# Earlier adjacency sums on VectorE and a one-column first power on GpSimd in a two-layer graph network kernel

## Chip, cores and metric

The kernel runs on one Trainium2 chip, on all 8 cores; each core holds two of the 16 graphs and nothing is exchanged between cores. The metric is the device time of the slowest core in microseconds, as the median over runs.

## Reference

Every graph has 512 nodes with 256 features and a dense adjacency matrix `adj` (512 x 512, with a self loop weight). Layer 0 is a normalised graph convolution, layer 1 is an attention-like diffusion; each is added to its input and layer-normalised.

```python
Ah = A + eye                                  # layer 0
dh = rsqrt(sum(Ah, axis=-1))                  # one factor for each node
out = relu(dh[:, None] * Ah * dh[None, :] @ (X @ kernel) + bias)
x1 = layernorm(x + out)
...                                           # layer 1
e = leaky_relu(sj[None, :] + si[:, None] + ab)
t = A * exp(e); t = t / (sum(t, axis=-1) + 1e-12)
H = (x1 @ W0 + b0) + t @ (x1 @ W1 + ...) + t @ t @ (x1 @ W2 ...)
y = layernorm(x1 + relu(H))
```

Only layer 0 is touched by the change: the degree sums, the factor `dh`, and the residual and layer norm behind the first convolution of graph 0.

## The kernel before, in words

Each engine has one hand-written program, executed in order; engines meet only through semaphores (`wait_ge`, `then_inc`). Nodes are cut into NB = 4 blocks of 128. The two graphs of a core (g = 0 and g = 1, "first" and "second" graph below) are interleaved by hand.

SyncE (L199) queues the loads in this order: the turned features of both graphs, `adj` of graph 0 in two halves of 512 KB, two small tensors, `adj` of graph 1 in two halves, then the weights of layer 1.

TensorE first runs warm-up products, then the feature products of both graphs. Then, for graph 0: `degrees(0, ...)` (L257), products with a matrix of ones that sum the columns of `adj` over the partitions; `unturn_x` (L268), which turns the features back for the residual; `aggregate(0, i)` (L290), the product of adjacency block row i with the scaled features, four steps j of two matmuls each. `aggregate(0, 0)` waits for the scaled features of block j before each step. The order around the change is: `aggregate(0, 0)`, `aggregate(0, 1)`, `unturn_x(0, 2)`, `aggregate(0, 2)`, `degrees(1, 0, 1)` (L397), `unturn_x(0, 3)`, `aggregate(0, 3)`, `unturn_x(1, 0)`, `unturn_x(1, 1)`, `aggregate(1, 0)` (L402), `aggregate(1, 1)`, `turn_x1(0, ...)` and so on. `degrees(1, 0, 1)` is one product over a tile in which VectorE has summed all four blocks of graph 1's adjacency: it waits for the third count of `blocks_summed[1]`.

VectorE makes that tile: `sum_pair(1, 0)` and `sum_pair(1, 1)` (L614) each add two blocks of one half of `adj`, and `sum_pairs(1)` (L619) adds the two results. `pick_degrees(g)` (L606) reads the degrees out of PSUM, one 128-wide instruction and one accumulator read for each of four columns. For each block of graph 0 it makes `make_h0` (L624: scale by `dh`, add bias), `make_r0` (L630: relu, add the residual), `row_stats`, `moments`, and for a pair of blocks `add_eps`.

GpSimd adds the self loop to the diagonal blocks (`add_loop`, L893), takes degrees to the power -1/2 (`root_degrees(g, i)`, L887, two columns at a time, called twice for each graph), and turns the variances into `rstd` (`root`, L899) and into `shift` (`make_shift`, L904). Its order around the change: four `add_loop(0, j)`, `root_degrees(0, 0)`, `root_degrees(0, 2)`, four `add_loop(1, j)`, `root(0, 0, 0, 2)`, `make_shift(0, 0, 0, 2)`, `root_degrees(1, 0)`, `root_degrees(1, 2)`, then splits of weights.

ScalarE scales the feature products by `dh` (`scale_xk`, L440): four times for graph 0, then a split of weights (`high_w2s`), `norm_x1(0, 0)`, `norm_x1(0, 1)` (L500, they wait for `shift`), and only then four times for graph 1, which `aggregate(1, 0)` waits for; behind these stand `high_w10` and the first split of the turned x1 (`high_x1t(0, 0)`, L447).

Of the kernel before, what the change touches and what calls it, by code (L numbers as in the profile page):

```python
# [24 lines left out]
ALU = mybir.AluOpType  # L25
# [11 lines left out]

def graph_layers(nc, x, x_t, adj_t, kern, bias, w2, w1, w0, wv_t, small, bk, out):
    G, _, NB, F = x.shape
    N = NB * P  # L40
    FB = F // P
# [15 lines left out]
    with ExitStack() as ctx:  # L57
        def sb(name, shape, dt=F32):
            return ctx.enter_context(nc.sbuf_tensor(name, shape, dt))
# [4 lines left out]
        def per_graph(make, name, *shape_dt):  # L64
            return [make(f"{name}_{g}", *shape_dt) for g in range(GRAPHS)]
# [16 lines left out]
        minus_half = sb("minus_half", [P, NB])  # L82
# [26 lines left out]
        deg1, dh = per_graph(sb, "deg1", [P, NB]), per_graph(sb, "dh", [P, NB])  # L109
# [38 lines left out]
        deg1_done, dh_done = per_graph(sem, "deg1_done"), per_graph(sem, "dh_done")  # L148
# [34 lines left out]
        def agg_ps(g, i):  # L183
            return bank[AGG_BANKS[g][i]][:, 0:F]
# [13 lines left out]
        @block.sync  # L198
        def _(sp):  # L199
            def load_at(g):  # L200
                for h in range(NB // 2):
                    sp.dma_start(at[g][:, 2 * h:2 * h + 2, :], adj_t[g, :, 2 * h:2 * h + 2, :]).then_inc(ld_at[g][h], 16)

            for f in range(FB):
                sp.dma_start(xt[0][:, f, :], x_t[0, :, f, :]).then_inc(ld_xt0[f], 16)
            sp.dma_start(xt[1][:, :, :], x_t[1]).then_inc(ld_xt1, 16)
            load_at(0)
            sp.dma_start(wv_t_raw, wv_t).then_inc(ld_wv, 16)
            sp.dma_start(bias0[:, :], bias.partition_broadcast(P)).then_inc(ld_bias0, 16)
            load_at(1)  # L210
            sp.dma_start(w2s_raw[:, :, 0:F], w2).then_inc(ld_w2, 16)
            sp.dma_start(w10_raw[:, :, 0:F], w1).then_inc(ld_w10, 16)
            sp.dma_start(w10_raw[:, :, F:2 * F], w0).then_inc(ld_w10, 16)
            sp.dma_start(bk_rep[:, :, :], bk.partition_broadcast(P)).then_inc(ld_bk, 16)

            sp.wait_ge(out_done[0], NB)
            sp.dma_start(out[0], y[0][:, :, :]).then_inc(stored, 16)
            for i in range(NB):
                if i < 2:
                    sp.wait_ge(out_done[1], i + 1)  # L220
                else:
                    sp.wait_ge(last_out_done, i - 1)
                sp.dma_start(out[1][:, i, :], y[1][:, i, :]).then_inc(stored, 16)
            sp.wait_ge(stored, 16 * (1 + NB))
# [366 lines left out]
        def _(dve):  # L591
# [14 lines left out]
            def pick_degrees(g):  # L606

                dve.wait_ge(deg_done[g], 1)
                dve.wait_ge(const_done, 5)
                for i in range(NB):  # L610
                    dve.tensor_tensor_reduce(deg_terms[:, i, :], bank[DEG_BANK][:, rows(i)], ident[:, :], 1.0, 1.0,
                                             ALU.mult, ALU.add, deg1[g][:, i:i + 1]).then_inc(deg1_done[g], 1)

            def sum_pair(g, h):  # L614
                dve.wait_ge(ld_at[g][h], 16)
                dve.tensor_tensor(block_sum[g][h], at[g][:, 2 * h, :], at[g][:, 2 * h + 1, :], ALU.add)\
                   .then_inc(blocks_summed[g], 1)

            def sum_pairs(g):  # L619
                dve.wait_ge(blocks_summed[g], 2)  # L620
                dve.tensor_tensor(block_sum[g][0], block_sum[g][0], block_sum[g][1], ALU.add)\  # L621
                   .then_inc(blocks_summed[g], 1)

            def make_h0(g, i):  # L624
                dve.wait_ge(agg_done[g], i + 1)
                dve.wait_ge(ld_bias0, 16)
                dve.scalar_tensor_tensor(r0[g][:, i, :], agg_ps(g, i), dh[g][:, i:i + 1], bias0[:, :], ALU.mult,  # L627
                                         ALU.add).then_inc(h0_done[g], 1)

            def make_r0(g, i):  # L630
                dve.wait_ge(h0_done[g], i + 1)
                dve.scalar_tensor_tensor(r0[g][:, i, :], r0[g][:, i, :], 0.0, x_ps(g, i), ALU.max, ALU.add)\  # L632
                   .then_inc(r0_done[g], 1)

            def row_stats(layer, g, i):
                src, ready = (r0[g], r0_done[g]) if layer == 0 else (r1[g], r1_done[g])
                dve.wait_ge(ready, i + 1)
                dve.bn_stats(stats[layer][g][:, i, :], src[:, i, :]).then_inc(stat_done[layer][g], 1)  # L638

            def moments(layer, g, i):  # L640
                dve.wait_ge(stat_done[layer][g], i + 1)
                dve.bn_aggr(mean_var[layer][g][:, i, :], stats[layer][g][:, i, :]).then_inc(moment_done[layer][g], 1)
# [73 lines left out]
            def take_score_weights():  # L716

                dve.wait_ge(score_w_done, 1)
                dve.tensor_copy(w2s_raw[:, :, F:NE],
                                bank[SCORE_W_BANK][:, 0:2 * FB].rearrange("p (f c) -> p f c", f=FB))\  # L720
                   .then_inc(score_w_taken, 1)
                dve.tensor_copy(bv_dot[:, :], bank[SCORE_W_BANK][:, 2 * FB:2 * FB + 2]).then_inc(score_w_taken, 1)
# [23 lines left out]
            sum_pair(0, 1)  # L746
            pick_degrees(0)
            take_score_weights()
            make_h0(0, 0)
            make_r0(0, 0)  # L750
            sum_pair(1, 0)
            make_h0(0, 1)
            make_r0(0, 1)
            row_stats(0, 0, 0)
            row_stats(0, 0, 1)
            sum_pair(1, 1)
            sum_pairs(1)
            moments(0, 0, 0)
            moments(0, 0, 1)
            add_eps(0, 0, 0, 2)  # L760
# [123 lines left out]

        @block.gpsimd
        def _(pool):
            def root_degrees(g, i):  # L887
                pool.wait_ge(const_done, 5)
                pool.wait_ge(deg1_done[g], i + 2)
                pool.tensor_tensor(dh[g][:, i:i + 2], deg1[g][:, i:i + 2], minus_half[:, 0:2], ALU.pow)\  # L890
                    .then_inc(dh_done[g], 2)

            def add_loop(g, j):  # L893
                pool.wait_ge(const_done, 5)
                pool.wait_ge(ld_at[g][j // 2], 16)
                pool.tensor_tensor(diag[g][:, j, :], at[g][:, j, rows(j)], ident[:, :], ALU.add)\  # L896
                    .then_inc(loop_added[g], 1)
# [6 lines left out]
            def make_shift(layer, g, i, n):  # L904

                pool.wait_ge(rstd_done[layer][g], i + n)
                for k in range(i, i + n):
                    pool.tensor_scalar(shift[layer][g][:, k:k + 1], mean_var[layer][g][:, k:k + 1, 0],  # L908
                                       rstd[layer][g][:, k:k + 1], -1.0, ALU.mult, ALU.mult)\
                        .then_inc(shift_done[layer][g], 1)  # L910
# [17 lines left out]
            def low_w2s():  # L928
                pool.wait_ge(w2s_hi_done, 1)
                pool.tensor_tensor(w2s_lo[:, :, :], w2s_raw, w2s_hi[:, :, :].bitcast(F32), ALU.subtract)\  # L930
                    .then_inc(w2s_lo_done, 1)
# [19 lines left out]
            set_constants()  # L951
            for j in range(NB):
                add_loop(0, j)
            root_degrees(0, 0)
            root_degrees(0, 2)
            for j in range(NB):
                add_loop(1, j)
            root(0, 0, 0, 2)
            make_shift(0, 0, 0, 2)
            root_degrees(1, 0)  # L960
            root_degrees(1, 2)
            low_w2s()
            root(0, 0, 2, 2)
            make_shift(0, 0, 2, 2)
# [75 lines left out]
```

## Time and profile before

| what | value |
|---|---|
| time of three runs | 85.91 us median (85.08 to 86.09) |
| time of the profiled execution | 85.71 us |
| its span on core 0, the slowest | 83.9 us (other cores 82.5 to 83.5) |
| outside the span | 1.8 us |
| TensorE busy | 73.7 us, 88% of the span |
| VectorE, ScalarE, GpSimd busy | 56.8, 40.9, 33.8 us |
| granted TensorE clock on core 0 | 0.995 of full speed |

The profile is one execution on the slowest core, taken by the hardware profiler. A timeline row gives the start, the time from the first start to the last end of a merged group, the engine, the source line, the operation with output and inputs, and the count; square brackets hold idle time of the engine just before it and what ended that. All starts are in microseconds from the start of the span.

### The profile page before, as it was taken

To read this page: it belongs to the slowest core of one execution; us is meant where nothing else is said; L and a number is where in the kernel's file an instruction comes from. 1 tells how busy PE (TensorE), PEld (TensorE's weight loads), DVE (VectorE), ACT (ScalarE), POOL (GpSimd) and SP (SyncE) were. 2 spreads that over 40 slices of the span, in tenths; PEclk is the share of its full clock that TensorE was granted. 3 is DMA by queue.
4 is the path that set the end of the run, shared out by engine and by line. 5 is a ranking of instruction groups with operands and counts; after the bars stand their busy time and mean duration, and the time that the engine had idled before them with its cause. 6 is when DMAs were issued, how large, how long until landed. Compare 5 with 4: busy or idle time off the path is not lost.

```text
span 83.9 us, 1458 instructions; the slowest of 8 cores (82.5 to 83.9 us)
## 1 busy us (share of the span) xinstructions
PE 73.7 (88%) x472; PEld 65.8 (78%) x472; DVE 56.8 (68%) x180; ACT 40.9 (49%) x83; POOL 33.8 (40%) x63
## 2 busy tenths in 40 slices
PE   3996599979949999999999999999999999999400
PEld 2785598678827889899688998899999999999300
DVE  2060475414896823999933679958999889999960
ACT  2410530070204926305799999999927340225220
POOL 4000009276008959722531340030630195966450
PEclk9999999999999999999999999999999999999997
DMA  1969989995100000000000000000000000000643
GB/s 18 308 90 231 189 330 349 300 335 191 42 0 0 4 0 0 0 0 0 0 0 12 4 0 0 0 0 0 8 0 0 0 0 0 0 12 0 250 149 101
DMA packets 3272, 6.13 MB, mean 73 GB/s; under 512 B 448, under 2 KB 1856, under 8 KB 3264
## 3 DMA queue, kind: packets, MB, share of 16 engines
q1 hardware_dynamic: 2976, 5.77, 22.7%
q10 hardware_dynamic: 288, 0.27, 1.0%
q8 instruction: 4, 0.07, 0.3%
q14 instruction: 4, 0.03, 0.1%
HBM read 4.98 MB, written 1.05 MB: 72 GB/s over the span
## 4 chain that ended last, share of the span: by engine, by line
PE 65%; DVE 14%; DMA 9%; issue 4%; ACT 2%; POOL 2%; POOLq 1%; SPq 0%; DVEq 0%; ACTq 0%
PE bank L231 14%; PE bank L233 14%; PE bank L232 14%; PE bank L297 11%; DMA xt<-in_x_t 9%; PE bank L263 3%; DVE r L627 3%; DVE r L632 3%; PE bank L242 2%; PE bank L247 2%; PE bank L308 2%; DVE stats L638 2%; PE bank L252 2%; POOL dh L890 1%; DVE y L621 1%
## 5 line engine op out<-in xcount | busy, mean ns | idle before, releaser
L901 POOL TENSOR_TENSOR rstd<-var_eps,minus_half 128x1 f32<-128x1 f32 (+1 forms) x12 | 7.3, 608 | 13.2 <-DVE var_eps L646 13.1
L915 POOL TENSOR_TENSOR u<-u,bias 128x256 f32<-128x256 f32 x8 | 6.4, 805 | 14.3 <-ACT u L457 14.2
L297 PE MATMUL bank<-u,at 128*128 128x256 f32 x48 | 12.0, 379 | 0.0
L297 PEld LDWEIGHTS bank<-u,at 128*128 128x128 f32 x48 | 8.8, 190 | 1.0
L233 PE MATMUL bank<-r_hi,m_lo 128*128 128x256 f32 x32 | 9.1, 283 | 0.0
L232 PE MATMUL bank<-r_lo,m_hi 128*128 128x256 f32 x32 | 9.1, 283 | 0.0
L231 PE MATMUL bank<-r_hi,m_hi 128*128 128x256 f32 x32 | 9.0, 283 | 0.0
L231 PE MATMUL bank<-v_hi,m_hi 128*128 128x258 f32 x32 | 9.0, 283 | 0.0
L233 PE MATMUL bank<-v_hi,m_lo 128*128 128x258 f32 x32 | 9.0, 281 | 0.0
L896 POOL TENSOR_TENSOR r<-at,ident 128x128 f32<-128x128 f32 x8 | 4.3, 563 | 11.6 <-DMA at<-in_adj_t 11.6
L232 PE MATMUL bank<-v_lo,m_hi 128*128 128x256 f32 x32 | 9.0, 280 | 0.0
L502 ACT ACTIVATE x<-r,shift,rstd 128x256 f32<-128x256 f32 x8 | 4.4, 592 | 8.0 <-POOL shift L908 8.0
L671 DVE TENSOR_TENSOR at<-at,e_exp 128x512 f32<-128x512 f32 x8 | 5.5, 688 | 3.6 <-ACT e_exp L479 3.6
L497 ACT ACTIVATE y<-r,shift,rstd 128x256 f32<-128x256 f32 x6 | 3.4, 596 | 8.1 <-POOL shift L908 8.1
L638 DVE BATCH_NORM_STATS2 stats<-r 128x6 f32<-128x256 f32 x16 | 6.6, 424 | 0.1
L231 PE MATMUL bank<-w_hi,t_hi 128*128 128x512 f32 x16 | 6.6, 413 | 0.0
L232 PE MATMUL bank<-w_lo,t_hi 128*128 128x512 f32 x16 | 6.3, 396 | 0.0
L233 PE MATMUL bank<-w_hi,t_lo 128*128 128x512 f32 x16 | 6.3, 392 | 0.0
L675 DVE TENSOR_TENSOR m_lo<-at,m_hi 128x512 fp32r<-128x512 f32 x8 | 6.2, 800 | 0.1
L380 PE MATMUL bank<-warm_up 128*128 128x512 f32 x14 | 4.9, 517 | 1.4 <-DVE warm_up L732 1.4
L231 PEld LDWEIGHTS bank<-r_hi,m_hi 128*128 128x128 f32 x32 | 6.1, 192 | 0.0
L233 PEld LDWEIGHTS bank<-r_hi,m_lo 128*128 128x128 f32 x32 | 6.1, 192 | 0.0
(92 smaller groups left out, 200.3 us busy)
## 6 DMA issues: line engine op xcount, KB each, us to landing
at<-in_adj_t SPq DMA_DIRECT2D x4, 512.0 KB, 11.4
xt<-in_x_t SPq DMA_DIRECT2D x2, 256.0 KB, 5.2
xt<-in_x_t SPq DMA_DIRECT2D x1, 512.0 KB, 8.5
e_leaky<-in_w SPq DMA_DIRECT2D x2, 256.0 KB, 11.1
out<-y SPq DMA_DIRECT2D x1, 512.0 KB, 2.9
out<-y SPq DMA_DIRECT2D x4, 128.0 KB, 2.2
bk_rep<-in_bk SPq DMA_DIRECT2D x1, 384.0 KB, 12.3
kern_raw<-in_kern ACTq DMA_DIRECT2D x1, 256.0 KB, 3.5
```

Source lines behind the costliest of these rows:

```text
L231: pe.matmul(dst[:, 0:r_hi.shape[-1]], l_hi, r_hi, start=(start and n == 0), stop=False)
L232: pe.matmul(dst[:, 0:r_lo.shape[-1]], l_hi, r_lo, start=False, stop=False)
L233: last = pe.matmul(dst[:, 0:r_hi.shape[-1]], l_lo, r_hi, start=False, stop=(stop and n == len(terms) - 1))
L297: last = pe.matmul(agg_ps(g, i), left, xkd[g][:, j, :], start=(j == 0), stop=(j == NB - 1))
L380: pe.matmul(bank[WARM_UP_BANK][:, :], warm_up[:, 0:P], warm_up[:, :], start=True, stop=True)
L502: act.activation(x1[g][:, i, :], r0[g][:, i, :], ACT.Identity, scale=rstd[0][g][:, i:i + 1], bias=shift[0][g][:, i:i + 1]).then_inc(x1_don ...
L638: dve.bn_stats(stats[layer][g][:, i, :], src[:, i, :]).then_inc(stat_done[layer][g], 1)
L671: dve.tensor_tensor(at[g][:, j, :], at[g][:, j, :], e_exp[:, j, :], ALU.mult).then_inc(s_done[g], 1)
L675: dve.tensor_tensor(s_lo[g][:, j, :], at[g][:, j, :], s_hi[g][:, j, :].bitcast(F32), ALU.subtract)\
L896: pool.tensor_tensor(diag[g][:, j, :], at[g][:, j, rows(j)], ident[:, :], ALU.add)\
L901: pool.tensor_tensor(rstd[layer][g][:, i:i + n], var_eps[layer][g][:, i:i + n], minus_half[:, 0:n], ALU.pow).then_inc(rstd_done[layer][g], n)
L915: pool.tensor_tensor(u10[g][:, i, 1, :], u10[g][:, i, 1, :], bias1[:, :], ALU.add)\
```

## The change

On VectorE the three instructions that sum the second graph's adjacency are moved up: `sum_pair(1, 0)` ahead of the first `make_h0`, and `sum_pair(1, 1)` with `sum_pairs(1)` behind the first `make_r0`, ahead of block 1's `make_h0`, `make_r0` and of both `row_stats`. On GpSimd `root_degrees` takes a count: for graph 0 the power is taken of column 0 alone and then of columns 1 to 3 together; for graph 1 it stays at two and two.

```diff
@@ VectorE's program
             take_score_weights()
+            sum_pair(1, 0)
             make_h0(0, 0)
             make_r0(0, 0)
-            sum_pair(1, 0)
+            sum_pair(1, 1)
+            sum_pairs(1)
             make_h0(0, 1)
             make_r0(0, 1)
             row_stats(0, 0, 0)
             row_stats(0, 0, 1)
-            sum_pair(1, 1)
-            sum_pairs(1)
             moments(0, 0, 0)
@@ GpSimd
-            def root_degrees(g, i):
+            def root_degrees(g, i, n):
                 pool.wait_ge(const_done, 5)
-                pool.wait_ge(deg1_done[g], i + 2)
-                pool.tensor_tensor(dh[g][:, i:i + 2], deg1[g][:, i:i + 2], minus_half[:, 0:2], ALU.pow)\
-                    .then_inc(dh_done[g], 2)
+                pool.wait_ge(deg1_done[g], i + n)
+                pool.tensor_tensor(dh[g][:, i:i + n], deg1[g][:, i:i + n], minus_half[:, 0:n], ALU.pow)\
+                    .then_inc(dh_done[g], n)
@@ GpSimd's program
-            root_degrees(0, 0)
-            root_degrees(0, 2)
+            root_degrees(0, 0, 1)
+            root_degrees(0, 1, 3)
...
-            root_degrees(1, 0)
-            root_degrees(1, 2)
+            root_degrees(1, 0, 2)
+            root_degrees(1, 2, 2)
```

## Rows read from the trace of the kernel before

**Rows 1.** TensorE's waits over the span: total us, times, longest.
```profile
PE bank L263 <- DVE y L621: 1.2, 1, 1.2
PE bank L297 <- ACT u L444: 0.5, 1, 0.5
PE bank L308 <- DVE v_lo L660: 0.2, 1, 0.2
```

**Rows 2.** The chain that ended last, 14 to 33 us: start, us, what.
```profile
23.99 0.70 DVE y L621
...
24.82 1.10 PE bank L263 x2
```

**Rows 3.** Timeline of TensorE: the aggregates of both graphs.
```profile
18.03 0.67 PE L297 MATMUL bank<-u,r 128*128 128x256 f32 x2 [0.48 <-ACT u L444]
18.54 1.89 PE L297 MATMUL bank<-u,at 128*128 128x256 f32 x8
...
23.07 0.59 PE L297 MATMUL bank<-u,at 128*128 128x256 f32 x2
...
28.14 0.60 PE L297 MATMUL bank<-u,r 128*128 128x256 f32 x2
```

**Rows 4.** Timeline of VectorE, 16 to 25 us.
```profile
16.13 0.08 DVE L611 DVE_READ_ACCUMULATOR2_ANT deg<- 128x1 f32 x1
...
16.77 0.08 DVE L611 DVE_READ_ACCUMULATOR2_ANT deg<- 128x1 f32 x1
...
20.03 0.48 DVE L627 SCALAR_TENSOR_TENSOR r<-bank,dh,bias 128x256 f32<-128x256 f32 x1 [2.21 <-PE bank L297]
...
20.89 0.69 DVE L616 TENSOR_TENSOR y<-at 128x512 f32<-128x512 f32 x1
...
22.62 0.75 DVE L638 BATCH_NORM_STATS2 stats<-r 128x6 f32<-128x256 f32 x2
23.28 0.68 DVE L616 TENSOR_TENSOR y<-at 128x512 f32<-128x512 f32 x1
23.99 0.69 DVE L621 TENSOR_TENSOR y<-y 128x512 f32<-128x512 f32 x1
24.60 0.24 DVE L642 BATCH_NORM_AGGREGATE mean_var<-stats 128x2 f32<-128x6 f32 x2
```

**Rows 5.** Timeline of GpSimd, 16 to 28 us.
```profile
16.60 1.38 POOL L890 TENSOR_TENSOR dh<-deg,minus_half 128x2 f32<-128x2 f32 x2 [1.58 <-DVE deg L611]
18.47 0.86 POOL L896 TENSOR_TENSOR r<-at,ident 128x128 f32<-128x128 f32 x2 [0.49 <-DMA at<-in_adj_t]
19.75 0.87 POOL L896 TENSOR_TENSOR r<-at,ident 128x128 f32<-128x128 f32 x2 [0.42 <-DMA at<-in_adj_t]
25.25 0.70 POOL L901 TENSOR_TENSOR rstd<-var_eps,minus_half 128x2 f32<-128x2 f32 x1 [4.63 <-DVE var_eps L646]
26.05 0.50 POOL L908 TENSOR_SCALAR shift<-mean_var,rstd 128x1 f32<-128x1 f32 x2
26.64 1.35 POOL L890 TENSOR_TENSOR dh<-deg,minus_half 128x2 f32<-128x2 f32 x2
```

**Rows 6.** Timeline of ScalarE, 17 to 29 us.
```profile
17.41 1.57 ACT L444 ACTIVATE u<-bank,dh 128x256 f32<-128x256 f32 x4 [6.11 <-POOL dh L890]
...
26.36 1.09 ACT L502 ACTIVATE x<-r,shift,rstd 128x256 f32<-128x256 f32 x2 [4.76 <-POOL shift L908]
27.44 1.57 ACT L444 ACTIVATE u<-bank,dh 128x256 f32<-128x256 f32 x4
```

**Rows 7.** GpSimd's groups by form: a power of one column.
```profile
L901 POOL TENSOR_TENSOR rstd<-var_eps,minus_half 128x1 f32<-128x1 f32 x8 | 4.5, 563 | 3.9 <-DVE var_eps L646 3.8
```

**Rows 8.** Core 1, adjacency tile: ns min/median/max, first and last start.
```profile
L616 DVE TENSOR_TENSOR y<-at x4: 672/688/952, 10.1 to 21.6; 128x512 f32<-128x512 f32 x4
```

**Rows 9.** Core 1, timelines of VectorE and GpSimd, 18 to 20 us.
```profile
19.19 0.68 DVE L616 TENSOR_TENSOR y<-at 128x512 f32<-128x512 f32 x1
...
18.42 0.87 POOL L896 TENSOR_TENSOR r<-at,ident 128x128 f32<-128x128 f32 x2 [1.31 <-DMA at<-in_adj_t]
```

## The prediction

> **What bounds the kernel now.** I read TensorE's waits first. Past its start-up TensorE waits three times only: 0.5 us for the first scaled block, 1.2 us for VectorE's sum of the second graph's adjacency, and 0.2 us late in the run [rows 1]. So it sets the end almost everywhere, and a change pays by what it takes out of these gaps. The chain that ended last says the same: it leaves TensorE, passes through the last sum (started 23.99) and comes back at 24.82 with the degree product [rows 2]. The timelines of 16 to 29 us then show what else is close behind.
>
> TensorE could have issued that degree product earlier. The last two matmuls of `aggregate(0, 2)` start at 23.07 [rows 3]; steps lie (1.89 - 0.38) / 7 = 0.215 us apart if the last of eight takes about 0.38 (0.59 less one step, which agrees with itself), so the next slot is 23.07 + 0.43 = 23.50. The product starts 1.32 later.
>
> **The power of graph 0.** The four accumulator reads start at 16.13 to 16.77, 0.21 apart [rows 4]: they end at 16.21, 16.43, 16.64, 16.85. Before, GpSimd starts the power at 16.60 [rows 5], 0.17 behind the second read; the two calls take 1.38, so 0.69 each.
>
> After: column 0 starts at 16.21 + 0.17 = 16.38 and takes 0.56 by the one-column row [rows 7], to 16.94. ScalarE starts 0.11 behind the end of a power (16.60 + 0.70 = 17.30, then 17.41 [rows 6]), so at 17.05, 0.36 earlier than now. TensorE's first step starts 0.62 behind ScalarE (18.03 less 17.41), at 17.67. But its second step needs block 1. Columns 1 to 3 start at 16.85 + 0.17 = 17.02. No row has three columns. One takes 0.56 and two take 0.70, so I take 0.84; the ends are 0.56 (as one column) and 1.38 (two calls of two). With 0.84 the power ends at 17.86, ScalarE starts block 1 at 17.97, and TensorE starts its second step at 18.59. Now that step starts at 18.54 [rows 3]. So the early first step only moves the wait between steps: the price is +0.05 us. With 0.56 it is -0.23, with 1.38 it is +0.59. Blocks 2 and 3 follow at ScalarE's pace, (1.57 - 0.47) / 3 = 0.37, faster than TensorE's 0.43 a step, and don't bind.
>
> On GpSimd the rows show growth with the columns, 0.14 us for one more [rows 5, 7]. The Trainium skill (GPSIMD Engine Reference, section 3.1, elementwise cycle accounting) has about 2.6 cycles an element at 1.2 GHz for a two-input add, and a fixed dispatch ahead of it. If a power went by that rule, a third column would add some 0.002 us, the call would take 0.70, and this term would be -0.09 in place of +0.05, the sum 84.7. The rows say that a power is far dearer by element than the add, so I stay with 0.84.
>
> **The moved sums.** VectorE is idle for 2.21 us ahead of the first `make_h0` at 20.03 [rows 4]. The first half of the second adjacency has landed by 18.47, when GpSimd, which waited for it, starts [rows 5]. So `sum_pair(1, 0)` runs from about 18.4 to 19.1 in that idle time and costs nothing. It then runs beside GpSimd's `add_loop`, which reads the same half. A sum that met that has taken 0.95 in place of 0.69 [rows 8]; it would still end by 19.4, ahead of 20.08. If the cover is gone (half landed after some 19.3), every us later costs one.
>
> The rest, with the +0.05 of above and strides between starts from rows 4:
> - `make_h0(0, 0)` 20.08, and 0.86 later (20.89 - 20.03) `sum_pair(1, 1)` at 20.94; its half had landed by 19.75 [rows 5].
> - `sum_pairs` 0.71 later (23.99 - 23.28) at 21.65, ended at 22.34, well ahead of TensorE's slot.
> - `make_h0(0, 1)` 0.61 later (24.60 - 23.99) at 22.26. Its product ends by about 21.8 (14 steps of 0.215 from 18.59, and the last one's tail), so block 1 is 0.5 us late against now; that is what the move costs.
> - Both statistics at 22.26 + 0.86 = 23.12, moments 0.66 later (23.28 - 22.62) at 23.78. Now the moments start at 24.60: 0.82 earlier. The sum that went into idle time and the small wait ahead of block 1 are gone.
>
> **TensorE's side.** The degree product starts at 23.50 + 0.05 = 23.55, 1.27 earlier than 24.82, and everything queued behind it up to `aggregate(1, 0)` could move by as much, to 28.14 - 1.27 = 26.87. What is late next is the second graph's scaled features:
> - GpSimd's `root` starts 0.65 behind the moments (25.25 - 24.60), at 24.43; `shift` 0.80 later at 25.23; `root_degrees(1, 0)` 0.59 later at 25.82. The degrees don't hold it: the product ends at 23.55 + 1.10 = 24.65, two reads take about 0.5, with GpSimd's 0.17 that is 25.3.
> - ScalarE's `norm_x1` starts 0.31 behind `shift` (26.36 - 26.05), at 25.54, and `scale_xk(1, 0)` 1.08 later at 26.62 [rows 6]. From GpSimd's side it may start 0.81 behind the power (17.41 - 16.60), at 26.63: a tie.
> - 0.62 later TensorE starts `aggregate(1, 0)`: 27.25 in place of 28.14. That is **0.89 us earlier**, with a new wait of 0.38 on ScalarE ahead of it.
>
> After 28.14 TensorE has one wait of 0.2 left [rows 1], and the work it waits for there is fed by its own turned x1, which moves along. GpSimd's splits of weights start behind `root_degrees(1, 2)` and ScalarE's `high_w10` behind the scaling, and both move by some 0.8 too. So the 0.89 should reach the end: 85.71 - 0.89 = 84.82 us against the profiled execution. The median of the runs shown, 85.91, is 0.20 higher; by it the sum is 85.02. I take 84.9 between the two.
>
> **Rivals.**
> - *The power is cheap in columns.* Three columns cost as little as one: -0.23 in place of +0.05 ahead of everything, so 0.28 more, 84.6 us (84.54 from the profiled execution). For it: a call has a large fixed part, 0.56 for one column. Against it: the step from 0.56 to 0.70 is in the rows. Chance 0.15.
> - *The power is dear in columns.* It takes up to 1.38, graph 0's product starts its second step at up to 19.13, and all behind it is 0.54 later than in the forecast: 85.4. No row excludes it, but each known call points lower. Chance 0.08.
> - *The normalisation becomes the bound.* The sums stand ahead of block 1's residual now. If each of the two took 0.95 as in rows 8, moments, `root`, `norm_x1` and the scaling come 0.5 later, TensorE waits 0.9 ahead of `aggregate(1, 0)`, and 85.3 is left. Against it: GpSimd has ended its `add_loop` calls at 20.62 [rows 5] and is idle beside these sums. Chance 0.10.
> - *The loads don't come.* Slower than before: VectorE stands in order at `sum_pair(1, 1)`, and block 1, the moments, the scaling and TensorE stand behind it, where before that sum came at 23.28. On core 0 the half was there 20.94 - 19.75 = 1.19 us ahead, on core 1 19.19 - 18.42 = 0.77 [rows 9]. From 1.19 + 0.89 = 2.1 us of delay on (1.7 on core 1) the change loses; at 3 us late it would be about 86.6 (85.71 + 3 - 1.19 - 0.89). The cores shown differ by parts of a us here, not by two. Chance 0.04.
> - *It doesn't do what it says.* The sums were not what TensorE waited for, and another wait ends at the same time: 85.8. Against it, the degree product starts 0.13 behind the sum's end (23.99 + 0.70) on the chain [rows 2]. Chance 0.05.
>
> **Numbers.** The forecast keeps 0.58 with 84.9. Its own size is uncertain by some 0.3, and single runs of before spread by 1.0. The range 84.2 to 85.7 takes in the cheap and the dear power and the late normalisation, and leaves out mainly the late loads and the far ends. 2% of 85.91 is 1.72 us, about what a measurement of this kernel can tell from no change. Only the cheap power together with a low draw gets there: 0.06. Slower by as much needs loads some 4 us late: 0.02. That leaves 0.92 for within 2%.
>
> **What would show it.** Right: TensorE's 1.2 us wait on the sum is gone, the degree product starts about 1.3 us earlier against the first aggregate, and a wait of about 0.4 on ScalarE's `u` stands ahead of `aggregate(1, 0)`; a three-column power of about 0.84, and a wait between the first and second step of `aggregate(0, 0)`. Wrong: a three-column power far from 0.84, VectorE waiting for the load ahead of a sum, TensorE waiting over 0.7 ahead of `aggregate(1, 0)`, or a new wait behind 28 us that takes the gain back.

## The result and the profile after

The changed kernel takes 85.25 us (median of 20 runs) against 86.0 us before: 0.9926 of the time, 95% interval 0.9897 to 0.9956. That is 0.64 us less (0.38 to 0.89), within 2%; the median lies in the range of 84.2 to 85.7. The medians take in a few slower runs, most of them with a lower granted clock on some cores, and the ratio leaves these out, so it gives 0.64 and not 0.75. The prediction had reckoned with 0.89 less, and its time, 84.9, is 0.35 under the median. The profiled execution took 84.96 us, its slowest core, core 3, 83.2 us.

TensorE's waits on core 3, as in [rows 1]:

```profile
PE bank L297 <- ACT u L444: 0.4, 2, 0.2
PE bank L308 <- DVE v_lo L660: 0.2, 1, 0.2
```

The 1.2 us on VectorE's sum is gone. In its place stand two waits on the scaled features `u`, 0.2 each (idle time is counted from the modelled end of the matmul before). TensorE's timeline shows where, to be held against [rows 3]:

```profile
17.68 0.67 PE L297 MATMUL bank<-u,r 128*128 128x256 f32 x2
18.55 1.99 PE L297 MATMUL bank<-u,at 128*128 128x256 f32 x8 [0.20 <-ACT u L444]
...
23.62 1.02 PE L263 MATMUL bank<-y,ones 128*128 128x512 f32 x2
...
26.43 0.60 PE L276 MATMUL bank<-ident,xt 128*128 128x128 f32 x4
27.27 0.67 PE L297 MATMUL bank<-u,r 128*128 128x256 f32 x2 [0.24 <-ACT u L444]
...
30.80 0.60 PE L308 MATMUL bank<-ident,x 128*128 128x128 f32 x4
```

The first step of graph 0's aggregate comes early (17.68), the second where it was (18.55, before 18.54), and the graph 1 aggregate starts at 27.27 where 27.25 was forecast. This core's degrees were read 0.04 us later than in the profile of before (15.96 against 15.92), so starts compare almost directly. By that clock the degree product (L263) comes 1.24 earlier. VectorE, against [rows 4]:

```profile
18.38 0.69 DVE L616 TENSOR_TENSOR y<-at 128x512 f32<-128x512 f32 x1 [0.52 <-DMA at<-in_adj_t]
20.15 0.48 DVE L627 SCALAR_TENSOR_TENSOR r<-bank,dh,bias 128x256 f32<-128x256 f32 x1 [1.08 <-PE bank L297]
...
21.01 0.68 DVE L616 TENSOR_TENSOR y<-at 128x512 f32<-128x512 f32 x1
21.73 0.69 DVE L621 TENSOR_TENSOR y<-y 128x512 f32<-128x512 f32 x1
22.34 0.48 DVE L627 SCALAR_TENSOR_TENSOR r<-bank,dh,bias 128x256 f32<-128x256 f32 x1
...
23.85 0.30 DVE L642 BATCH_NORM_AGGREGATE mean_var<-stats 128x2 f32<-128x6 f32 x2
```

The first sum lies in the idle time ahead of `make_h0`, held for 0.52 by the load. The prediction had named such a wait as a sign of being wrong. It stands on five of the eight cores here, 0.52 to 0.74 long, and costs nothing: `make_h0` starts 4.18 or 4.19 from the first degree read on all eight, since the idle time covers it. The other two follow `make_r0`, and the moments start at 23.85 where they had started at 24.60. GpSimd and ScalarE, against [rows 5, 6]:

```profile
24.57 0.71 POOL L901 TENSOR_TENSOR rstd<-var_eps,minus_half 128x2 f32<-128x2 f32 x1 [3.78 <-DVE var_eps L646]
25.37 0.50 POOL L908 TENSOR_SCALAR shift<-mean_var,rstd 128x1 f32<-128x1 f32 x2
25.83 1.37 POOL L890 TENSOR_TENSOR dh<-deg,minus_half 128x2 f32<-128x2 f32 x2
```

```profile
17.06 0.47 ACT L444 ACTIVATE u<-bank,dh 128x256 f32<-128x256 f32 x1 [5.80 <-POOL dh L890]
18.02 1.20 ACT L444 ACTIVATE u<-bank,dh 128x256 f32<-128x256 f32 x3 [0.49 <-POOL dh L890]
...
25.67 1.09 ACT L502 ACTIVATE x<-r,shift,rstd 128x256 f32<-128x256 f32 x2 [4.21 <-POOL shift L908]
26.67 1.54 ACT L444 ACTIVATE u<-bank,dh 128x256 f32<-128x256 f32 x4
```

ScalarE waits twice for a power, and the second graph's scaling stands straight behind the two normalisations. By form, the power of three columns took 0.86, of one 0.56:

```profile
L890 POOL TENSOR_TENSOR dh<-deg,minus_half 128x3 f32<-128x3 f32 x1 | 0.9, 862 | 0.1
L890 POOL TENSOR_TENSOR dh<-deg,minus_half 128x1 f32<-128x1 f32 x1 | 0.6, 556 | 1.3 <-DVE deg L611 1.3
```

**A clock for all cores.** The loads arrive at different times on different cores, so I count from the start of VectorE's first degree read of graph 0 (15.92 on core 0 before, 15.96 on core 3 after) to TensorE's first turn of x1 (31.60 and 30.80). Behind that turn nothing depends on the change: from it to the start of the last output normalisation all cores take 49.60 to 49.63 us before and 49.60 to 49.64 after. The turn, in us by core:

| kernel | 0 | 1 | 2 | 3 | 4 | 5 | 6 | 7 |
|---|---|---|---|---|---|---|---|---|
| before | 15.68 | 15.68 | 15.68 | 15.68 | 15.68 | 15.69 | 15.68 | 15.68 |
| changed | 14.84 | 14.83 | 14.83 | 14.84 | 15.04 | 15.12 | 14.97 | 14.84 |
| sums only | 14.89 | 14.90 | 14.75 | 14.76 | 14.76 | 14.75 | 14.75 | 14.75 |
| power only | 15.75 | 15.75 | 15.79 | 15.75 | 15.76 | 15.75 | 15.76 | 15.76 |
| loops late | 14.82 | 14.83 | 14.82 | 14.83 | 14.84 | 14.84 | 14.84 | 14.83 |
| scalings first | 14.36 | 14.36 | 14.36 | 14.35 | 14.36 | 14.99 | 14.36 | 14.47 |
| all | 14.29 | 14.29 | 14.29 | 14.45 | 14.29 | 14.29 | 14.28 | 14.28 |
| all, single powers | 14.11 | 14.08 | 14.43 | 14.07 | 14.60 | 14.43 | 14.08 | 14.51 |
| late load, changed | 15.43 | 18.15 | 17.61 | 17.58 | 18.61 | 14.90 | 17.14 | 16.96 |
| late load, before | 16.35 | 15.69 | 16.10 | 16.29 | 16.64 | 15.68 | 17.84 | 15.69 |

Five cores of the changed kernel gain 0.84 to 0.85, three gain less: 0.64 on core 4, 0.57 on core 5, 0.71 on core 6. Core 5 shows why, first VectorE, then GpSimd:

```profile
20.43 0.98 DVE L616 TENSOR_TENSOR y<-at 128x512 f32<-128x512 f32 x1
21.44 0.69 DVE L621 TENSOR_TENSOR y<-y 128x512 f32<-128x512 f32 x1
```

```profile
19.99 0.86 POOL L896 TENSOR_TENSOR r<-at,ident 128x128 f32<-128x128 f32 x2 [0.73 <-DMA at<-in_adj_t]
```

The second half landed late enough that GpSimd's two self loops, which wait for the same half, run beside VectorE's sum, and that takes 0.98 in place of 0.68. VectorE itself didn't wait for the load. On each of the three cores one of the two sums is longer: 0.89 on core 4, 0.98 on core 5, and 0.83 for `sum_pairs` on core 6. The run *loops late* below tests this reading.

### The profile page after: what moved, and what is told of

It reads as the page before. It is cut to its first block, busy times and chain, and to the rows that moved or that the text cites. A ratio compares the mean times of both kernels' runs of the same rounds, so it can differ in the third digit from the quotient of the medians.

```text
span 83.2 us, 1458 instructions; the slowest of 8 cores (82.1 to 83.2 us)
## 1 busy us (share of the span) xinstructions
PE 74.7 (90%) x472; PEld 66.5 (80%) x472; DVE 57.1 (69%) x180; ACT 40.9 (49%) x83; POOL 34.7 (42%) x63
## 4 chain that ended last, share of the span: by engine, by line
PE 59%; DVE 14%; DMA 9%; issue 5%; ACT 4%; POOL 4%; POOLq 1%; SPq 0%; DVEq 0%; ACTq 0%
PE bank L231 14%; PE bank L233 14%; PE bank L232 14%; DMA xt<-in_x_t 9%; PE bank L297 6%; DVE r L627 3%; DVE r L632 3%; PE bank L263 2%; PE bank L242 2%; PE bank L308 2%; DVE stats L638 2%; POOL dh L890 2%; PE bank L252 2%; PE bank L247 2%; POOL rstd L901 2%
## 5 line engine op out<-in xcount | busy, mean ns | idle before, releaser
L896 POOL TENSOR_TENSOR r<-at,ident 128x128 f32<-128x128 f32 x8 | 5.2, 673 | 10.9 <-DMA at<-in_adj_t 10.8
L380 PE MATMUL bank<-warm_up 128*128 128x512 f32 x14 | 6.0, 610 | 1.4 <-DVE warm_up L732 1.4
L380 PEld LDWEIGHTS bank<-warm_up 128*128 128x128 f32 x14 | 4.4, 320 | 2.6 <-DVE warm_up L732 1.4
L444 ACT ACTIVATE u<-bank,dh 128x256 f32<-128x256 f32 x8 | 3.2, 467 | 6.3 <-POOL dh L890 6.3
```

Source lines behind the costliest of these rows:

```text
L380: pe.matmul(bank[WARM_UP_BANK][:, :], warm_up[:, 0:P], warm_up[:, :], start=True, stop=True)
```

## The experiments

Each is timed against the kernel before on the same chip; the table above has the turns of its profile.

**Sums only.** Graph 0's power back to two and two.

```diff
-            root_degrees(0, 0, 1)
-            root_degrees(0, 1, 3)
+            root_degrees(0, 0, 2)
+            root_degrees(0, 2, 2)
```

> The moved sums stay, the power of graph 0 is again two and two columns. Theory (the sums pay, the one-column power pays nothing): measured from VectorE's first degree read, the first make_h0 comes at 4.11 us as before (4.19 in the changed kernel) and the first turn of x1 at 14.75 to 14.84 (15.68 before, 14.84 in the changed kernel); the time is 0.6 to 0.9 us under before, equal to the changed kernel or 0.07 better. Rival (the early power carries part of the gain): the turn comes at 15.1 or later and the time is 0.3 us above the changed kernel's.

Measured: `make_h0` at 4.11 to 4.12, the turn at 14.75 or 14.76 on six cores and at 14.9 on two; time 0.991 of before (0.9875 to 0.9944). The sums alone carry the whole gain, and without the split power the turn is 0.08 earlier still. The difference in time from the changed kernel can't be resolved. On the two late cores the loads had come late, GpSimd's self loops ran on beside the sums, and `sum_pairs` took 0.83 in place of 0.69.

**Power only.** VectorE's order as before, the powers one and three.

```diff
             take_score_weights()
-            sum_pair(1, 0)
             make_h0(0, 0)
             make_r0(0, 0)
-            sum_pair(1, 1)
-            sum_pairs(1)
+            sum_pair(1, 0)
...
             row_stats(0, 0, 1)
+            sum_pair(1, 1)
+            sum_pairs(1)
```

> The one-column and three-column powers stay, the sums stand where they stood before. Theory: TensorE's first step comes 0.36 us earlier, its second at the old place; make_h0 at 4.19, the turn at 15.68 to 15.76 from the first degree read, TensorE's wait of about 1.2 us on the last sum is back; time within 0.3 us of before. Rival (the early power carries part of the gain): the turn comes at 15.4 or earlier and the time is 0.3 us or more under before.

Measured: 0.9992 of before (0.9965 to 1.002), `make_h0` at 4.18 to 4.19, the turn at 15.75 to 15.79. TensorE's waits on its slowest core:

```profile
PE bank L263 <- DVE y L621: 1.2, 1, 1.2
PE bank L297 <- ACT u L444: 0.2, 1, 0.2
PE bank L308 <- DVE v_lo L660: 0.2, 1, 0.2
```

The 1.2 us on the sum is back. The wait on `u` is 0.2 in place of the 0.5 of [rows 1], yet every core's turn is 0.06 to 0.11 later. The wait was moved from ahead of the first step to between the first and the second: the second step starts 2.59 from the degree read, where it had been 2.62. Behind the wait its group of eight matmuls then takes 1.99 in place of 1.89, so the 0.03 is more than lost. The rival falls.

**Loops late.** The changed kernel with two self loops of graph 1 moved behind its powers, where they are still early enough for TensorE.

```diff
-            for j in range(NB):
-                add_loop(1, j)
+            add_loop(1, 0)
+            add_loop(1, 1)
             root(0, 0, 0, 2)
             make_shift(0, 0, 0, 2)
             root_degrees(1, 0, 2)
             root_degrees(1, 2, 2)
+            add_loop(1, 2)
+            add_loop(1, 3)
```

> The changed kernel with the self loops of the second graph's blocks 2 and 3 added behind root_degrees(1, 2, 2) on GpSimd, so that they no longer run beside VectorE's sums. Theory (on three cores of the changed kernel's profile the turn came 0.13 to 0.28 us late because GpSimd read the same half beside the sums, each of which then took up to 1.0 in place of 0.7): sum_pair(1, 1) to sum_pairs and on takes 0.72 and 0.61 on all cores, the turn comes at 14.84 on all eight, and the time is 0 to 0.2 us under the changed kernel's. Rival (the late load itself held VectorE): some cores still show the turn at 15.0 or later, with a wait on the DMA ahead of sum_pair(1, 1).

Measured: the turn at 14.82 to 14.84 on all eight cores, on two of them although the first half landed so late that `sum_pair(1, 0)` waited 1.3 us for it. No wait on the DMA stands ahead of `sum_pair(1, 1)`. Whether the second half came as late here as on the three cores can be read from the loads themselves. On core 5 (the two loads of the second adjacency: when they were queued, and how long until they landed):

```profile
L202 SPq DMA_DIRECT2D at<-in_adj_t x2: 541/562/582, 4.6 to 5.2; - x2
DMA to landing us min/median/max: 13.4/13.8/14.1
```

The second of them landed at about 19.4, some 4.5 from this core's first degree read at 14.90, and no sum was longer. Over the 24 cores of the changed kernel, sums only and scalings first, the second half landed 4.4 or later on seven, and just these seven lost time in the two later sums; on the others it landed by 4.0. With the two loops out of the way, in this run and in the two below that also move them, it landed at 4.5 to 5.1 on six of 24 cores, and none lost time to GpSimd in these sums. So the loss goes to GpSimd's working beside VectorE, and only on one of the seven (below) to the load as well. The time, 0.9905 (0.9868 to 0.9943), overlaps with the changed kernel's; a gain of up to 0.3 us on some cores is too small for it.

**Scalings first.** In the changed kernel, graph 1's scalings go ahead of graph 0's normalisations, and its powers ahead of `shift`.

```diff
@@ ScalarE
-            norm_x1(0, 0)
-            norm_x1(0, 1)
             for i in range(NB):
                 scale_xk(1, i)
+            norm_x1(0, 0)
+            norm_x1(0, 1)
@@ GpSimd
             root(0, 0, 0, 2)
-            make_shift(0, 0, 0, 2)
             root_degrees(1, 0, 2)
             root_degrees(1, 2, 2)
+            make_shift(0, 0, 0, 2)
```

> The changed kernel with the second graph's powers ahead of shift on GpSimd and its four scalings ahead of the two normalisations on ScalarE. Theory (ahead of aggregate(1, 0) the normalisation's chain is now the bound): TensorE's wait there goes, aggregate(1, 0) comes about 0.4 us earlier against the degree product, the turn at about 14.45 from the first degree read, time some 0.4 us under the changed kernel's. Rival (the next wait ends at the same time: the residual of block 2 for unturn_x(1, 1), or the late normalisation for the turn of x1): TensorE waits elsewhere before the turn and the gain is under 0.15 us.

Measured: 0.9841 of before (0.9807 to 0.9874), the turn at 14.35 or 14.36 on six cores. TensorE on its slowest core:

```profile
26.35 0.60 PE L276 MATMUL bank<-ident,xt 128*128 128x128 f32 x4
26.78 0.60 PE L297 MATMUL bank<-u,r 128*128 128x256 f32 x2
```

There is no wait left ahead of graph 1's aggregate: its first step takes the slot right behind the four turns. In the changed kernel it starts 0.84 behind them (27.27 less 26.43), here 0.43. That is 0.41 for the wait, and 0.07 more because the first two matmuls after a wait take 0.67 and without one 0.60. The next bound of the forecast, the second graph's scaled features behind the normalisation, was the right one, and the rival falls. In time the run is about 0.7 under the changed kernel, where some 0.4 was expected; the intervals don't overlap, but they are too wide to tell 0.7 from the 0.48 of the profile. This run also shows the loads rival once. On core 5 VectorE:

```profile
20.53 0.69 DVE L616 TENSOR_TENSOR y<-at 128x512 f32<-128x512 f32 x1 [0.53 <-DMA at<-in_adj_t]
21.26 0.83 DVE L621 TENSOR_TENSOR y<-y 128x512 f32<-128x512 f32 x1
```

It waited 0.53 for the half, the final sum ran beside GpSimd, and the turn there came at 14.99.

**All, and all with single powers.** Sums moved, loops late, scalings first; graph 0's power two and two, or four calls of one column:

```diff
-            root_degrees(0, 0, 2)
-            root_degrees(0, 2, 2)
+            for i in range(NB):
+                root_degrees(0, i, 1)
```

> Moved sums, two and two columns for graph 0's power, the self loops of blocks 2 and 3 late, and the second graph's powers and scalings first. Theory (each of the four acts on a wait of its own): make_h0 at 4.11 us from the first degree read, the turn at about 14.28 on every core whose second half doesn't land behind 4.97; time 0 to 0.2 us under the run with the scalings first (84.4 to 84.6). Rival (without the early power or with GpSimd's order changed a new wait appears): the turn at 14.5 or later on most cores.

> As the run before, but graph 0's power in four calls of one column. Theory (0.55 us a call, ends about 1.02, 1.57, 2.11, 2.66 us behind the first degree read's start, and TensorE's four steps of the first aggregate follow them one by one): TensorE's first step at 1.72 to 1.75, make_h0 at about 4.0 to 4.1, the turn at about 14.2; time within 0.1 us of the run with two and two. Rival (a call costs more than 0.55 in a row, 0.66 as between the one-column and the three-column call): the last scaling comes later than with two and two, make_h0 at 4.3 or later and the turn at 14.5.

Measured: 0.9846 (0.9802 to 0.989) and 0.9849 (0.9796 to 0.9902), not to be told from the run with the scalings first alone. In the profile *all* has the turn at 14.28 or 14.29 on seven cores, as expected; on core 3 the first half landed so late that `make_h0` came 0.3 late. Single powers reach 14.07 to 14.11 on four cores, 0.2 earlier than *all*, with `make_h0` at 3.90 or 3.91; on the other four the turn comes at 14.43 to 14.60. On core 4 GpSimd:

```profile
16.66 0.56 POOL L890 TENSOR_TENSOR dh<-deg,minus_half 128x1 f32<-128x1 f32 x1 [1.00 <-DVE deg L611]
17.18 0.55 POOL L890 TENSOR_TENSOR dh<-deg,minus_half 128x1 f32<-128x1 f32 x1
17.70 0.55 POOL L890 TENSOR_TENSOR dh<-deg,minus_half 128x1 f32<-128x1 f32 x1
18.22 1.08 POOL L890 TENSOR_TENSOR dh<-deg,minus_half 128x1 f32<-128x1 f32 x1
```

and VectorE:

```profile
18.20 0.69 DVE L616 TENSOR_TENSOR y<-at 128x512 f32<-128x512 f32 x1
```

The fourth power met `sum_pair(1, 0)` and took 1.08 in place of 0.55. It starts 2.00 or 2.01 from the degree read on all eight cores. The first sum started by 1.98 on the four cores with the late turn, where this power took 0.90 to 1.08, and at 2.16 or later on the other four, where it took 0.55. The rival's numbers came in on these four cores, but not its cause: calls in a row cost 0.52 to 0.55, and only one that starts beside a two-input sum is longer.

**Late load, in the changed kernel and in the kernel before.** SyncE queues the second adjacency behind three weight loads.

```diff
-            load_at(1)
             sp.dma_start(w2s_raw[:, :, 0:F], w2).then_inc(ld_w2, 16)
             sp.dma_start(w10_raw[:, :, 0:F], w1).then_inc(ld_w10, 16)
             sp.dma_start(w10_raw[:, :, F:2 * F], w0).then_inc(ld_w10, 16)
+            load_at(1)
```

> The changed kernel with SyncE's loads of the second graph's adjacency queued behind the three weight loads of layer 1 (768 KB), so that they land some 2 to 3 us later. Theory (moved up, the sums have about 1 us of slack against the load and VectorE stands there in order): VectorE waits for the DMA ahead of sum_pair(1, 1), the turn comes at 15.7 to 16.8 from the first degree read in place of 14.84, time 0.5 to 1.5 us over the changed kernel. Rival (the load has slack enough): the turn stays under 15.2 and the time within 0.3 us of the changed kernel's.

> The kernel before with the same late loads of the second adjacency. Theory (there sum_pair(1, 1) stood at 7.36 us from the first degree read, 2.3 us later than in the changed kernel, and a late half finds it still hidden): the turn at 15.7 to 16.0, time within 0.4 us of before, and so equal to or under the changed kernel with late loads. Rival (the load order itself costs as much in either kernel): 0.5 us or more over before, as the changed kernel loses.

Measured: the changed kernel takes 1.0213 of before (1.0149 to 1.0278), the kernel before 1.0106 (1.0027 to 1.0185). Both lose, so the second expectation was too low: 0.9 over before is more than the 0.5 that its rival named, though half of what the changed kernel loses (1.8). The first, at 0.5 to 1.5 us over the changed kernel, was too low as well: it is about 2.5 (1.0213 less 0.9926, of 86.0). The loads came later than I had reckoned, and mostly VectorE stood at `sum_pair(1, 0)`, not at `sum_pair(1, 1)`. Core 4 of the changed kernel:

```profile
21.74 0.69 DVE L616 TENSOR_TENSOR y<-at 128x512 f32<-128x512 f32 x1 [4.25 <-DMA at<-in_adj_t]
22.35 0.48 DVE L627 SCALAR_TENSOR_TENSOR r<-bank,dh,bias 128x256 f32<-128x256 f32 x1
...
24.25 0.69 DVE L616 TENSOR_TENSOR y<-at 128x512 f32<-128x512 f32 x1 [0.97 <-DMA at<-in_adj_t]
```

Here `make_h0`, whose product had long been ready, waits behind a sum that waits for a load. In the order of before the sum stands 3.2 us later (4.97 from the degree read in place of 1.81). The order that wins with the loads on time has the later turn when they are late (median over the cores 17.4 against 16.2). Part of that may be chance, as the loads came later in the first of the two profiles. But cores on which the load held the first sum until about the same time say the same: until 5.94 and 5.98 the turn is at 17.58 and 17.61 in the changed kernel, and with the order of before, until 5.85, at 16.29. Whether the changed kernel is slower in time too is not settled: the intervals overlap a little and rest on four and three runs, and its single runs of 87.2 to 90.0 overlap with 86.5 and above for the other.

## Why the prediction held, and where it didn't

- *TensorE's wait on the sums is what pays.* It held: sums alone give the whole gain, the power alone gives none, and the degree product comes 1.24 earlier where 1.27 was forecast.
- *The power moves a wait and costs 0.05.* The wait moved as forecast, and a three-column call took 0.86 against the 0.84 reckoned from the one- and two-column rows. The Trainium skill (GPSIMD Engine Reference, section 3.1) has a cost by element for an add; an estimate by it gave 0.70, and the measurement decides. The cost came out at 0.07 to 0.08, but that it is near 0.05 is luck. The second step was to start 0.05 later and starts 0.03 earlier (2.59 against 2.62 from the degree read), because TensorE began it 0.53 behind ScalarE (18.55 less 18.02) and not 0.62. Against that stands the restart of TensorE behind the new wait, which the prediction had at nothing: 1.99 in place of 1.89 for the eight matmuls from there on.
- *The next bound is the second graph's scaling behind the normalisation, 0.38 of wait.* Held: 0.84 - 0.43 = 0.41 between the starts (0.24 of it after the modelled end of the last turn), and taking that bound away makes the kernel faster than the changed one.
- *The rest of 0.89 reaches the end.* What is left at the turn does: behind it all cores take the same time. But only 0.84 is left there on an undisturbed core. Graph 1's aggregate starts 0.91 earlier (11.31 against 12.22 from the degree read), as forecast; then its first two matmuls, which follow the new wait, take 0.67, where without a wait they had taken 0.60. The prediction had each restart of TensorE as free. The restart that fell away, at the degree product (1.10 before, 1.02 now), brings nothing back, since it lies ahead of the new wait.
- *GpSimd is idle beside the two sums.* This step failed on three of eight cores. It was read from core 0 of one execution, where the self loops ended at 20.62 [rows 5]. In the changed kernel's profile the second half came later on three cores (GpSimd's loops on it began at 4.51 to 5.09 us from the degree read, on core 0 of before at 3.83), they ran into the sums, and these cores lost 0.13 to 0.28 by it. The rival on the normalisation had this at 0.5 if both sums were hit, with a chance of 0.10; one sum was hit on each of these cores. The Trainium skill has it that GpSimd contends with VectorE instructions that have two SBUF inputs (GPSIMD Engine Reference, section 8); the traces agree, 0.98 against 0.68 for the sum and 1.08 against 0.55 for a power.
- *Loads late by two us, 0.04.* The mechanism is shown by the late-load run, though there VectorE stood mostly at the first sum and not at `sum_pair(1, 1)`, and as a wait of 0.53 on one core of one other profile. In the changed kernel's own profile no core waits at `sum_pair(1, 1)`.

The step that was mis-sized is thus the 0.89 itself: 0.84 on most cores, 0.57 to 0.71 on three, and 0.64 (0.38 to 0.89) in the time of the slowest. That the restarts and GpSimd make up the difference between 0.89 and 0.64 fits the profiles, but the interval, which reaches to 0.89, is too wide to show it.

## What to carry to other kernels

When an in-order engine has idle time ahead of one instruction, move up what another engine waits for, and then work out which wait ends next: here the next one, a scaling queued behind normalisations nobody needed yet, brought the turn another 0.48 earlier, over half of the first 0.84. Splitting off the first column of a batch helps only if the consumer's second step isn't held by the rest of the batch: one and three columns cost 0.08 here, four single ones gained 0.2 where nothing disturbed them. An instruction moved up into a gap brings its own waits and its neighbours along: read on every core how long its load had been there, and what GpSimd does beside it.

## What the runs showed that was not expected

- A GpSimd power of one column that started beside a two-input VectorE sum took 0.90 to 1.08 us in place of 0.55, though it touches one column of a small tile and nothing of what the sum reads. On all four cores it ended 0.41 behind the sum, whenever that had started, and the sum itself kept its 0.69. So here the one that came second paid, as if it had waited the sum out; no run tests that further.
- A restart of TensorE after a wait costs something on top of the wait: two matmuls of 256 columns took 0.67 us in place of 0.60, and the eight behind the wait inside graph 0's aggregate 0.10 more. The granted clock did not drop there: it is 1.00 from 17 to 19 us and in this window of core 3 of the changed kernel (length, busy time and count of TensorE's matmuls and weight loads, VectorE, ScalarE and GpSimd, then the clock and the DMA):

```profile
27.00:29.00 2.00, 1.76 (x9) 1.59 (x9) 1.58 (x7) 2.00 (x5) 1.58 (x3) 1.00 0.01 4
```
